# VectorE's routing tables cut in two parts over other steps of an expert loop

**Trace summary.** One profiled execution on the slowest core, in us unless ns is written; L12 is line 12 of the kernel. 1 busy time (PEld: TensorE's weight loads), 2 busy tenths in 40 slices (PEclk: granted clock), 3 DMA queues, 4 the chain that ended last, 5 costly groups with the idle time before them and its releaser, 6 DMA issues.

```text
span 379.3 us, 7340 instructions
## 1 busy us (share of the span) xinstructions
PE 320.2 (84%) x2167; PEld 269.6 (71%) x2167; DVE 236.4 (62%) x729; ACT 170.8 (45%) x347; POOL 226.0 (60%) x257
## 2 busy tenths in 40 slices
PE   1799999996189999889529999988999999999930
PEld 0566666622058887768418989988999999999920
DVE  2487666445265469998937678786645445456844
ACT  2355554422122444328305544445544555447833
POOL 3477444130295863888887467257777777764650
PEclk9999999999589999999958999999999999999975
DMA  7991000003622324905032313133432232328425
GB/s 213 311 219 47 3 0 0 2 1 76 150 56 57 73 56 153 295 31 194 30 84 62 90 49 100 47 84 92 114 91 85 78 87 84 91 71 300 175 102 194
DMA packets 26074, 38.38 MB, mean 101 GB/s; under 512 B 5508, under 2 KB 16280, under 8 KB 25512
## 3 DMA queue, kind: packets, MB, share of 16 engines
q1 hardware_dynamic: 20408, 28.64, 27.2%
q0 software_dynamic: 4320, 8.92, 7.1%
q10 hardware_dynamic: 1312, 0.40, 0.4%
HBM read 22.16 MB, written 12.60 MB: 92 GB/s over the span
## 4 chain that ended last, share of the span: by engine, by line
PE 66%; DVE 10%; POOL 8%; DMA 7%; issue 4%; ACT 2%; SPq 1%; ACTq 0%; POOLq 0%; DVEq 0%
PE psum L1130 18%; PE psum L1114 11%; PE psum L916 9%; PE psum L1107 5%; POOL xs_dram L653 4%; PE psum L905 3%; PE psum L1010 3%; PE psum L896 3%; PE psum L983 3%; POOL shared L638 2%; PE psum L1099 2%; DMA T<-in_x 2%; PE psum L1022 2%; PE psum L928 1%; DMA xs_dram<-images,idx_dispatch 1%
## 5 line engine op out<-in xcount | busy, mean ns | idle before, releaser
L683 POOL DMA_INDIRECT y_dram<-spec,idx_scatter x71 | 69.4, 977 | 29.4 <-issue 17.7
L653 POOL DMA_INDIRECT xs_dram<-images,idx_dispatch x64 | 67.1, 1049 | 32.6 <-issue 18.2
L1130 PE MATMUL psum<-RS,xgt_hl 128*128 x142 | 51.7, 364 | 5.1 <-DVE shared L1537 4.4
L832 ACT ACTIVATE shared<-psum 128x384 f32<-128x384 f32 x71 | 34.3, 488 | 42.9 <-PE psum L1130 42.8
L1537 DVE TENSOR_TENSOR shared<-shared,psum 128x384 f32<-128x384 f32 x71 | 38.0, 552 | 21.3 <-ACT shared L832 20.9
L1130 PE MATMUL psum<-w_hi,xgt_hl 128*128 x142 | 48.6, 342 | 0.0
L1130 PE MATMUL psum<-w_lo,xgt_hl 128*128 x142 | 37.5, 345 | 0.0
L1543 DVE COPY spec<-psum 128x256 f32<-128x256 f32 (+1 forms) x36 | 15.1, 420 | 32.3 <-PE psum L1099 28.4
L580 POOL TENSOR_TENSOR buf<-star 128x512 f32<-128x512 f32 (+1 forms) x8 | 10.2, 1269 | 41.7 <-DVE star L1193 41.7
L983 PE MATMUL psum<-RS,coef 128*128 128x512 f32 x48 | 20.8, 509 | 14.9 <-DMA RS<-r_dram 11.7
L916 PE MATMUL psum<-xp_s,sp 128*64 128x256 f32 x288 | 32.9, 381 | 0.0
(11 more groups left out here) (203 smaller groups left out, 676.5 us busy)
## 6 DMA issues: line engine op xcount, KB each, us to landing
shared<-xs_dram SPq DMA_DIRECT2D x71, 65.0 KB, 1.9
star<-in_w SPq DMA_DIRECT2D x2, 1536.0 KB, 9.0
rw<-spec SPq DMA_DIRECT2D x8, 256.0 KB, 3.6
turned_b<-spec SPq DMA_DIRECT2D x8, 256.0 KB, 4.1
images<-y_dram SPq DMA_DIRECT2D x8, 256.0 KB, 4.5
out<-T SPq DMA_DIRECT2D x8, 256.0 KB, 2.0
spec<-in_w SPq DMA_DIRECT2D x1, 1536.0 KB, 6.4
shared<-in_sp_even SPq DMA_DIRECT2D x1, 1280.0 KB, 14.2
```

Source lines behind the costliest of these rows:

```text
L653: pool.indirect_dma_start(xs_dram, bass.IndirectOffsetOnAxis(ap=idx_dispatch[:, b, k, t:t + 1], axis=0), XR[:, 2 * b + t // 4, t % 4, :], ...
L683: pool.indirect_dma_start(y_dram, bass.IndirectOffsetOnAxis(ap=idx_scatter[:, j:j + 1], axis=0), yo[:, b * P:b * P + P], None).then_inc(S[ ...
L832: act.activation(silu[j % 2], p_h1[j % 2][:, 0:HID], ACT.Silu).then_inc(S["f_silu"], 1)
L1130: mm = pe.matmul(h[:, 0:HID], xgt[j // 2 % 2][xs][:, j % 2 * P:j % 2 * P + P], w_hl[ws][:, cols], start=(n == 0), stop=(n == 2))
```

**Old kernel.**

- Time, median of 3 runs: 381.22 us (379.19 to 381.61)
- Profiled execution, span: 379.3 us
- PE busy: 320.2 us (84%)
- DVE busy: 236.4 us (62%)
- POOL busy: 226.0 us (60%)
- ACT busy: 170.8 us (45%)
- Chain that ended last: PE, DVE, POOL: 66%, 10%, 8%
- One undisturbed step of the loop (the chain has its first products at 288.65 and at 292.96 us): 4.31 us
- POOL scatter L683, x71: 977 ns each
- POOL dispatch L653, x64: 1049 ns each

**Computes.**

```python
def _L0_ffn_ref(x, gate_w, w1, w3, w2):
    NUM_EXPERTS = 8
    TOP_K = 2
...
    gate_logits = xf @ gate_w.T
    weights, indices = jax.lax.top_k(gate_logits, TOP_K)
    weights = jax.nn.softmax(weights, axis=-1)
...
    for e in range(E):
        h = jax.nn.silu(xf @ w1[e].T) * (xf @ w3[e].T)
        y = h @ w2[e].T
        out = out + combine[:, e:e + 1] * y
...
x = x + _L0_conv_ref(_ln_c(x), ...)
t = _to_tokens(x)
t = t + _L0_ffn_ref(_ln_t(t), L0_ffn_gate_w, L0_ffn_w1, L0_ffn_w3, L0_ffn_w2)
x = _from_tokens(t, x)
```

**Change tried.** The tables of rounds 2, 3 and 4 are made in two parts, `table_ends` and `table_experts`, in different steps. Round 2's move from steps 3 and 4 to steps 4 and 5, round 3's from 5 and 6 to 6 and 7, round 4's from 10 and 11 to 11, 12 and 13. The choice of batch 3 moves from steps 7 to 9 to steps 8 to 10, and with it TensorE's `rank(3)`, `place_slots(3)` and `place_rest(3)`; the exponential of the mixtures and the mixtures follow one step later. No instruction is added or taken away.

```diff
--- before.py
+++ after.py
@@ -864,7 +864,7 @@
                 op.then_inc(S["f_act"], 1)
                 if p in (0, 2):
                     normalise_tokens(PAIRS - 2 + p // 2, p // 2)
-                if p == 12:
+                if p == 13:
                     act.wait_ge(S["q_ready"], 1)
                     act.activation(q_exp, q_diff, ACT.Exp).then_inc(S["q_exp_done"], 1)
                 if JOIN_STEP <= p < JOIN_STEP + EARLY:
@@ -1159,7 +1159,7 @@
                         late_gating(p - 2)
                     if p == 3:
                         rank(2)
-                    if p == 9:
+                    if p == 10:
                         rank(3)
                     mm = down(p - 2)
                 if p + 2 < STEPS:
@@ -1426,14 +1426,20 @@
             def by_part(a, n, parts):
                 return a[:, 0:n * parts].rearrange("p (t e) -> p t e", e=parts)
 
-            def table_numbers(r):
-
-                n = FIRST[r + 1] - FIRST[r]
+            def table_parts(r):
+
                 whole = r == ROUNDS - 1
                 parts = 2 * E if whole else E
-
+                return FIRST[r + 1] - FIRST[r], whole, parts, [a[:, 0:parts] for a in (q_e32, q_new, q_end, q_step)]
+
+            def table_numbers(r):
+                table_ends(r)
+                table_experts(r)
+
+            def table_ends(r):
+
+                n, whole, parts, (words, new, end, step) = table_parts(r)
                 have = q_used[:, E:3 * E] if whole else q_have
-                words, new, end, step = (a[:, 0:parts] for a in (q_e32, q_new, q_end, q_step))
                 if whole:
                     then(dve.tensor_tensor(pad_at[0:1, :], q_total[r][0:1, :], q_first[0:1, :], ALU.add))
                     then(dve.tensor_scalar(words, q_total_all[:, (r - 1) * E:(r + 1) * E], float(P - 1), None, ALU.add))
@@ -1450,6 +1456,10 @@
                     then(dve.tensor_scalar(step[:, E - 1:E], step[:, E - 1:E], float(-E * REGION), None, ALU.add))
                     then(dve.tensor_scalar(step[:, 2 * E - 1:2 * E], have[:, 2 * E - 1:2 * E], -1.0, float(REGION),
                                            ALU.mult, ALU.add))
+
+            def table_experts(r):
+
+                n, whole, parts, (words, new, end, step) = table_parts(r)
                 past = by_part(q_jcmp, n, parts)
                 number = q_expert[:, FIRST[r]:FIRST[r + 1]]
                 then(dve.tensor_tensor(past, q_tile[:, 0:n].unsqueeze(2).to_broadcast([P, n, parts]),
@@ -1574,8 +1584,8 @@
                     op = y_copy(p - 2)
                 if 2 <= p < 6:
                     late_logit_copy(p - 2)
-                if p in (3, 9):
-                    place_slots((2, 3)[p // 9])
+                if p in (3, 10):
+                    place_slots((2, 3)[p // 10])
                 if p + 2 < STEPS:
                     op = x_low(p + 2)
                 op.then_inc(S["f_dve"], 1)
@@ -1589,27 +1599,27 @@
                     choose_count(2)
                 if p == 3:
                     place_rest(2)
-                    table_numbers(2)
-                if p == 4:
-                    table_rows(2)
-                if p == 5:
-                    table_numbers(3)
-                if p == 6:
-                    table_rows(3)
-                if p == 7:
+                if p in (4, 6):
+                    table_ends(p // 2)
+                if p in (5, 7):
+                    table_experts(p // 2)
+                    table_rows(p // 2)
+                if p == 8:
                     dve.wait_ge(S["b_logit"], PAIRS + 2)
                     choose_place(3, 0)
-                if p == 8:
+                if p == 9:
                     choose_place(3, 1)
                     choose_count(3)
                     dve.tensor_tensor(q_diff, q_m[1], q_m[0], ALU.subtract).then_inc(S["q_ready"], 1)
-                if p == 9:
+                if p == 10:
                     place_rest(3)
-                if p == 10:
-                    table_numbers(4)
                 if p == 11:
+                    table_ends(4)
+                if p == 12:
+                    table_experts(4)
+                if p == 13:
                     table_rows(4)
-                if p == 13:
+                if p == 14:
                     mixtures()
                 if JOIN_STEP <= p < JOIN_STEP + EARLY:
                     if p > JOIN_STEP:
```

**Predicted.** TensorE was taken to set the expert loop's pace, 4.31 us per undisturbed step. The sum ran -1.4 us at step 15, +1.6 at step 18, about +3.8 at step 33: 381.22 + 3.8 = 385.0 us, range 381.8 to 387.2.

**Effect.** Slower: a run takes 1.7% more time than it did.

| | before | after |
|---|---|---|
| Time, median | 381.42 us (379.19 to 381.86, 6 runs) | 387.00 us (385.48 to 390.11, 6 runs) |
| Ratio to before, 95% interval | | 1.0169 (1.0138 to 1.0200): 6.4 us slower |
| Span of the profiled execution | 379.3 us | 385.8 us |
| PE busy | 320.2 us | 328.3 us |
| DVE busy | 236.4 us | 234.7 us |

The ratio compares all runs of both kernels and is not that of the two medians, which lie 5.6 us apart. The same instructions ran, and TensorE was busy 8.1 us longer with them. Of these, 3.7 us lie ahead of the part that the change touches, where the two programs are the same; in the rest of the loop TensorE was busy 152.0 us instead of 147.6, and there part of its matmuls ran at a lower clock.

What follows compares the result with a forecast made beforehand.

Steps and rivals of the forecast that it cites:

- the sum for the join: At step 33, where the loop's end is set: about 3.8 us later than before, with the tail behind it unchanged.
- TensorE's waits behind the tables of steps 3 and 10: In the expert loop: splitting the tables removes about 1.2 us at step 3 and most of 2.7 us at step 10.
- round 2's rows would come out too late for tiles 16 and 17: After step 5's extras: rows at about 229.9 instead of 224.6, tile 17 late for TensorE, 1.2 us lost again.
- the forecast of 1.4 us ahead at step 15: Running sum of gains and losses in the expert loop at step 15: -1.4 us.
- GpSimd would start the last dispatches later: Last choice moves from step 9 to 10: dispatches start about 5.3 us later, at 254.2, and the whole queue shifts.
- a half us for step 7: Table halves of 2.8 to 3.1 us at steps 5, 7 and 12 exceed VectorE's free time: a half us returns.
- The 3 us at step 17: Reused y buffers come late for step 17's copy, about 287.2 against 283, costing TensorE some 3 us.
- the total at step 18: Running sum of gains and losses in the expert loop at step 18: +1.6 us.
- the join would pass the shift on: ScalarE's weighing of step 31, at 345.2 with under 1 us to spare, slides with GpSimd's queue and sets the loop's end.

**Why the prediction had the cause and missed the size.**

The step that failed is the sum for the join, where the expert results are first weighed and added. It counted a start of GpSimd's dispatches 5.3 us later, and 7.8 us came; and it put at nothing the lower clock of TensorE behind a wait, which cost 1.5 us at the tiles of round 2 and 1.6 us at the join.

The main cause of the measured 6.4 us is GpSimd's queue. The choice of the last batch of tokens, made one step later, and the waits ahead of it, started GpSimd's dispatches 7.8 us later in the loop, counted from VectorE's y copy in step 2. From the first of them GpSimd issues indirect DMAs end to end, so that ScalarE's first weighing of results comes 95.6 to 96.2 us later in every kernel that waited for them. The kernel before had an estimated 1.4 us to spare at that point: its loop took 153.08 us from step 2 to the last y copy, while its first dispatch at 37.08, some 95.8 us of queue and the 18.8 us from first weighing to last y copy of a kernel whose clock did not fall there make 151.7. So 7.8 - 1.4 = 6.4 us arrive at the join, and 1.6 us more come from matmuls at a lower clock behind it, 8.1 us in the loop of the profiled execution in all. That the 6.4 us at the join equal the 6.4 us of the times is chance: the profiled execution was 8.1 us longer from step 2 on and 6.5 us in its whole span, as it had reached step 2 1.55 us sooner than that of the kernel before. With the choice alone one step later, and no table cut, the kernel was 3.7 us slower; with the join one step later in the changed kernel, it was 1.7 us slower than before instead of 6.4.

Point by point:

- That cutting the tables would remove TensorE's waits behind the tables of steps 3 and 10 was right: at step 5 the changed kernel was 0.96 us ahead (1.2 forecast), and from step 10 to 11 it gained 2.5 us (2.7 forecast). Cutting the last round's tables alone, with the choice where it was, made the kernel 2.9 us faster.
- That round 2's rows would come out too late for tiles 16 and 17 was right, and the wait too: 1.83 us between steps 5 and 6. The term missed what follows a wait. TensorE's granted clock was 0.57 to 0.58 for the next 4 us, which cost 1.47 us more in step 7. The prediction said that 1.2 us would be lost here (its own times for tile 17, landing at 232.7 and wanted at 230.8, are 1.9 us apart), and it was 3.3.
- So the forecast of 1.4 us ahead at step 15 was wrong: the kernel was 0.8 us behind. Most of the 2.2 us between lies in that term.
- That GpSimd would start the last dispatches later, and that the whole queue would shift with it, was right. The size was not: 5.3 us were forecast and 7.8 came, of which 4.35 are the step itself and 3.45 the lag that the changed kernel had by then. The lag is made of the 3.3 us of tiles 16 and 17 and 1.1 us lost by step 10 behind step 7 with its two table parts, for which TensorE waited 0.87 us, less 0.96 gained before. The prediction had a half us for step 7.
- The 3 us at step 17, for result buffers that come free late, was the wrong term. VectorE's copy did wait 2.59 us for a scatter, but TensorE lost about 0.5 us between steps 15 and 18 by it. It had just lost 1.4 us at step 16, to a wait that the prediction did not name: SyncE issues eight pad rows for 7.7 us once the last tables are there, in front of the load of tile 36, and with the last tables two steps later the transposes of tiles 36 and 37 waited for it (0.45 and 0.54 us on their rows). By luck the total at step 18 came near the forecast, 2.7 us against 1.6.
- That the join would pass the shift on was right, and was what decided the sign. The sum there is what failed in size: 3.8 us were forecast up to step 33, 8.1 came in the traces and 6.4 in the times. 2.5 of the missing 4.3 us are the later start of the queue, and 1.6 the low clock behind TensorE's wait of 3.57 us, on which the prediction had nothing. Its text gives the weighing under 1 us to spare, but its sum, 5.3 less 3.8, took 1.5 us off; the traces give 1.4.

After the change, TensorE's wait behind step 7's table parts, VectorE's copy of step 17, SyncE's pad rows with the load of tile 36 behind them, and the transposes of tiles 36 and 37:

```profile
243.21 0.44 PE L1130 MATMUL psum<-RS,xgt_hl 128*128 x1 [0.87 <-DVE shared L1547]
```

```profile
286.69 0.42 DVE L1553 COPY spec<-psum 128x256 f32<-128x256 f32 x1 [2.59 <-DMA y_dram<-spec,idx_scatter]
```

```profile
269.11 7.74 SPq L507 DMA_DIRECT2D xs_dram<-in_pads  x8
277.44 61.87 SPq L513 DMA_DIRECT2D shared<-xs_dram  x35
```

```profile
279.46 0.30 PE L1099 MATMUL psum<-ident,shared 128*128 128x128 f32 x1 [0.45 <-DMA shared<-xs_dram]
280.30 0.33 PE L1099 MATMUL psum<-ident,shared 128*128 128x128 f32 x1 [0.54 <-DMA shared<-xs_dram]
```

What stays open: the profiled executions differ by up to 3.2 us before the change acts (step 2's y copy is at 208.65 to 211.81 us), so traces were compared from there on, and 8.1 us in the traces stand against 6.4 us (5.3 to 7.6) in the times. How much of the loss the later tables of round 2 carry is uncertain: with them put back in the changed kernel the first dispatch came 3.6 us sooner and the traced loop was 4.1 us shorter, but the time fell by 1.6 us alone, with intervals that overlap. The cut of the last round's tables alone gave 2.9 us (1.9 to 4.0) in the times and 1.5 in the traces, and no run says why. The later tables of rounds 3 and 4 were not tried alone in the changed kernel.

**What to carry to other kernels.**

An engine that is 60% busy over the span can still issue without a pause for 90 us. If later work waits for the end of that queue, the moment at which the queue starts is on the critical path, however far the work that starts it seems from the end: here, in the traces, what the last tokens' places came later beyond 1.4 us of slack reached the join. Cut long side work of VectorE into parts by all means, but keep in place the part that other engines' queues hang on; the last round's cut alone, with the choice left in its step, gave 2.9 us. Where a forecast puts a wait in front of TensorE, add what the matmuls behind it may cost at the lower clock, here some 1.5 us behind two of the waits and nothing behind others.

**What the runs showed of the hardware.**

- TensorE's granted clock was 1.00 through its waits and fell behind some of them. After the change it was 0.57 to 0.58 from 232 to 236 us, once TensorE had been busy 1.11 of 3 us, and 1.00 again from 236 us; and it was 0.50 from 356 to 357 us, once TensorE had been busy 0.07 of 2 us from 352 to 354. The rows at 1.00 and 0.50 are the two levels, 2.4 and 1.2 GHz, and those between are read here as means of stretches that hold both. The kernel before stood 2.5 us ahead of step 12 and kept 1.00 (rows below: the waits by total, times and longest, then the windows), longer than the 1.9 us after which the clock fell, so the length of a wait alone didn't decide it. Each fall cost 1.5 to 1.6 us. The Trainium skill, page "TensorE: Matmul & The Clock Gate", section "What's actually happening", says that the array's clock has just those two levels and that activity lets it have the higher one; the trace agrees with both, by its rows at 0.50 and 1.00 and by its return to 1.00 while TensorE was busy without a pause from 232 us on.

```profile
PE psum L1130 <- DVE shared L1537: 4.4, 5, 2.5
```

```profile
255.00:257.40 2.40, 0.00 (x0) 0.00 (x0) 2.16 (x9) 0.38 (x1) 1.79 (x3) 1.00 0.19 62
257.40:259.50 2.10, 2.04 (x12) 2.05 (x13) 2.03 (x7) 0.49 (x1) 1.49 (x3) 1.00 0.10 32
```

- GpSimd issued one indirect DMA of 128 rows every 1.26 us, 0.96 us busy and 0.30 us of issue, dispatches and scatters alike, 72 of them in a row in the kernel before and 76 after the change (one in each run was longer, 1.41 and 1.12 us). The Trainium skill, page "DMA: Bandwidth & Descriptors", section "SWDGE vs HWDGE vs iDMA", says that the descriptors of DMAs issued from GpSimd are computed by software on its cores; that each DMA keeps GpSimd busy for 0.96 us in the trace agrees with it.
- A wait put down to VectorE had GpSimd behind it, through a scatter, a load and ScalarE: the row of TensorE's timeline named the last link alone, and only the chain of waits showed the others.
